# One refinement of the triangular inverse per group, and decay sums read from DRAM

## What was changed

- The sums of the log-decays within a chunk are taken once at the start, transposed, stored to DRAM, and read back for each group with one DMA that repeats the rows over all partitions; GpSimd masks them in place. The matmuls that formed them per group (D_0, D_1) and GpSimd's spread tables go.
- In place of a first solve, a product with B and a correction in every chunk, the inverse T of a group is refined once (R: B times T, with B as two half-precision parts; T: the inverse times that; VectorE adds), and a chunk has one solve.
- Queries are kept as they leave the convolution, in channel order; their norm enters at the output's own norm. The sums of squares of the queries and of the outputs are taken by GpSimd in halving steps.
- The pair level of the inverse, on the transposed side, is a product with a selection of the identity and a mask instead of eight transposes and a copy. The last level now forms both sides.
- All keys are scaled by 32, and all lists of order and the fill-in transposes (CLOCK_FILL) are new.

```diff
...
+            sp.wait_ge(rows_copied, 1)
+            sp.dma_start(g_store.rearrange("k c h i -> (c h) k i"), g_rows[:]).then_inc(g_stored, 16)
...
+            v.tensor_copy(g_sums[:], sums).then_inc(g_copied, 1)
+            dve.wait_ge(g_copied, 1)
+            v.tensor_tensor(tab_b[:].rearrange("p k c h -> p c k h"), by_head(beta_all[:]), by_head(g_sums[:]),
+                            ALU.subtract)
+            dve.wait_ge(g_turned, 1)
+            v.tensor_copy(g_rows[:].rearrange("p k i -> p (k i)"), psum[5][:, 0:KINDS * P]).then_inc(rows_copied, 1)
...
+            def load_decay(g):
+                wait(sp, kk_scaled, g - DECAY_SLOTS + 1)
+                wait(sp, m_ready, (g - DECAY_SLOTS + 1) // KINDS)
+                wait(sp, last_ready, g - DECAY_SLOTS + 1)
+                head, kind = g // KINDS, g % KINDS
+                rows = g_store[kind, :, head * REP:(head + 1) * REP, :].rearrange("c h i -> c (h i)")
+                sp.dma_start(decay[:, g % DECAY_SLOTS].rearrange("p (c h) i -> p c (h i)", h=REP),
+                             rows.unsqueeze(0).to_broadcast([P, CH, REP * P])).then_inc(decay_loaded[g % DECAY_SLOTS], 16)
+
...
-            def decay_sums(p):
...
-            def transpose_pairs(g):
-                wait(pe, pair_ready, g + 1)
-                wait_front_bank("B_t2", g)
+            def pair_columns(g):
+                wait(pe, b_rounded, g + 1)
+                wait(pe, inv_ready[LEVELS - 1], g)
                 for u in range(UNITS):
-                    last = nc.tensor.transpose(front[:].bitcast(F16)[:, u * P:(u + 1) * P], inv_h[:, g % 2, u, :],
-                                               consts["ident_h"][:])
-                last.then_inc(pair_T_done, 1)
+                    last = mm(bank_b[0][:, u * P // 2:(u + 1) * P // 2], b_h[:, g % 2, u, :],
+                              even_blocks(consts["ident_h"][:], 1), start=True, stop=True)
+                last.then_inc(pair_done, 1)
...
                     last.then_inc(inv_t_done[l].sem, 1)
-                    if l == LEVELS - 1:
-                        return
...
+            def times_inverse(p):
+
+                def emit(g):
+                    wait(pe, inv_ready[LEVELS - 1], g + 1)
+                    wait(pe, b_split, g + 1)
+                    wait_c_bank(f"R_{p}", g)
+                    for i in range(HALF):
+                        u = p * HALF + i
+                        out = c_bank(f"R_{p}", g)[:, i * P:(i + 1) * P]
+                        mm(out, b_h[:, g % 2, u, :], inv[:, g % 2, u, :], start=True, stop=False)
+                        last = mm(out, b_l[:, g % 2, u, :], inv[:, g % 2, u, :], start=False, stop=True)
+                    last.then_inc(bt_done, 1)
+                return emit
+
+            def inverse_times(p):
+
+                def emit(g):
+                    wait(pe, bt_rounded, 2 * g + p + 1)
+                    wait(pe, inv_t_ready[LEVELS - 1], g + 1)
+                    wait_c_bank(f"T_{p}", g)
+                    for i in range(HALF):
+                        u = p * HALF + i
+                        last = mm(c_bank(f"T_{p}", g)[:, i * P:(i + 1) * P], bt_h[:, u, :], inv_h[:, g % 2, u, :],
+                                  start=True, stop=True)
+                    last.then_inc(tbt_done, 1)
+                return emit
+
...
+            def solve(name):
+
                 def emit(on):
-                    for need in needs:
-                        n = updates(on.kind, on.n) if need is key_ready else on.n
-                        wait(pe, need[on.kind], n + 1)
+                    wait(pe, refined, 2 * on.g + on.pair + 1)
+                    wait(pe, r_ready[on.kind], on.n + 1)
                     wait_c_bank(name, on)
                     for h in range(REP):
-                        last = mm(c_bank(name, on)[:, h * P:(h + 1) * P], lhs_of(on, h), rhs[:, on.kind, h, :],
-                                  start=True, stop=True)
-                    last.then_inc(done[on.kind], 1)
-                return emit
-
-            def inv_t_of(on, h):
-                return inv_t[:, on.slot, on.c * REP + h, :]
-
-            def first_w(name):
-                product = unit_product(name, inv_t_of, resid_r, w0_done, r_rounded)
+                        last = mm(c_bank(name, on)[:, h * P:(h + 1) * P], inv_t[:, on.slot, on.c * REP + h, :],
+                                  resid[:, on.kind, h, :], start=True, stop=True)
+                    last.then_inc(w_done[on.kind], 1)
...
+            def query_squares(g):
+                head = g // KINDS
+                wait(act, tok_done[QUERY], head + 1)
+                wait(act, ssum_done[QUERY], head)
+                copy(flat(q_squares[:]), a_bank("A_t1", g)[:], ACT.Square).then_inc(q_squared, 1)
...
+                    wait(act, decay_masked, g + 1)
                     for i in range(HALF):
                         u = p * HALF + i
                         c = (g % KINDS) * CH + u // REP
-                        last = copy(decay[:, u, :], front[:, i * P:(i + 1) * P], ACT.Exp,
-                                    bias=tab_b[:, g // KINDS, c, u % REP:u % REP + 1])
+                        rows = decay[:, g % DECAY_SLOTS, u, :]
+                        last = copy(rows, rows, ACT.Exp, bias=tab_b[:, g // KINDS, c, u % REP:u % REP + 1])
...
-            def store_pairs(g):
-                wait(act, pair_T_done, g + 1)
-                wait(act, q_done[LEVELS - 1], g - 1)
-                copy(flat(inv[:, g % 2]), front[:].bitcast(F16), ACT.Copy).then_inc(pair_inv, 1)
...
-                    wait(act, (inv_done + [inv_t_done[-1]])[l], g + 1)
-                    if l < LEVELS - 1:
-                        copy(even_blocks(inv[:, g % 2], s), bank_b[0][:].rearrange(shaped, u=UNITS, s=s),
-                             ACT.Copy).then_inc(inv_ready[l].sem, 1)
-                    if l == LEVELS - 1:
-                        wait(act, cw_done[g % KINDS], reused(g // KINDS))
-                    new = inv_h[:, g % 2] if l < LEVELS - 1 else inv_t[:, g % SLOTS]
-                    copy(odd_blocks(new, s), bank_b[1][:].rearrange(shaped, u=UNITS, s=s),
+                    wait(act, inv_done[l], g + 1)
+                    copy(even_blocks(inv[:, g % 2], s), bank_b[0][:].rearrange(shaped, u=UNITS, s=s),
+                         ACT.Copy).then_inc(inv_ready[l].sem, 1)
+                    copy(odd_blocks(inv_h[:, g % 2], s), bank_b[1][:].rearrange(shaped, u=UNITS, s=s),
...
+            def round_products(p):
+
+                def emit(g):
+                    wait(act, bt_done, 2 * g + p + 1)
+                    wait(act, tbt_done, 2 * (g - 1) + p + 1)
+                    copy(flat(half(bt_h, p)), c_bank(f"R_{p}", g)[:], ACT.Copy).then_inc(bt_rounded, 1)
...
-            def output_square_sums(on):
+            def square_outputs(on):
                 wait(act, gated, on.m + 1)
-                wait(act, o_eps, on.m)
                 wait(act, out_done, on.m)
-                for u in range(HALF):
-                    last = copy(o_T[:, u, :], o_tok[:, u, :], ACT.Square, accum_out=o_sum[:, u:u + 1])
-                last.then_inc(o_summed, 1)
+                copy(flat(o_T[:]), flat(o_tok[:]), ACT.Square).then_inc(o_squared, 1)
 
...
+            def mask_pairs(g):
+                wait(dve, pair_done, g + 1)
+                wait(dve, bt_done, 2 * (g - 1))
+                mask = consts["pair_even"][:].rearrange("p (k s) -> p k s", s=1).unsqueeze(1)
+                nc.vector.tensor_tensor(even_blocks(inv[:, g % 2], 1),
+                                        bank_b[0][:].rearrange("p (u k s) -> p u k s", u=UNITS, s=1),
+                                        mask.to_broadcast([P, UNITS, P // 2, 1]), ALU.mult).then_inc(pair_inv, 1)
...
-            def residual(name):
-                def emit(on):
-                    wait(dve, bw_done[on.kind], on.n + 1)
-                    nc.vector.tensor_tensor(flat(resid_r[:, on.kind]), flat(resid[:, on.kind]),
-                                            c_bank(name, on)[:, 0:REP * P],
-                                            ALU.subtract).then_inc(resid_ready[on.kind], 1)
-                return emit
-
-            def correct(name):
-                def emit(on):
-                    wait(dve, cw_done[on.kind], on.n + 1)
-                    w = flat(w_val[:, on.kind])
-                    nc.vector.tensor_tensor(w, w, c_bank(name, on)[:, 0:REP * P],
-                                            ALU.add).then_inc(w_ready[on.kind], 1)
+                    for h in range(REP):
...
+            def refine(p):
+
+                def emit(g):
+                    wait(dve, tbt_done, 2 * g + p + 1)
+                    wait(dve, w_done[g % KINDS], reused(g // KINDS))
+                    nc.vector.scalar_tensor_tensor(
+                        flat(half(inv_t[:, g % SLOTS], p)), c_bank(f"T_{p}", g)[:], -0.5 / B_SCALE,
```

(122 more changed lines are left out.)

578 lines of the change are left out of this document (255 added, 323 removed).

## The program it belongs to

```python
q = _l2norm(q) * DK ** (-0.5)
k = _l2norm(k)
def step(S, inp):
    qt, kt, vt, gt, bt = inp
    S = S * jnp.exp(gt)[..., None, None]
    kv_mem = jnp.einsum('bhk,bhkv->bhv', kt, S)
    delta = (vt - kv_mem) * bt[..., None]
    S = S + kt[..., None] * delta[:, :, None, :]
    o = jnp.einsum('bhk,bhkv->bhv', qt, S)
    return (S, o)
gated = core * _silu(z)
gated = gated * jax.lax.rsqrt(jnp.mean(gated * gated, axis=-1, keepdims=True) + EPS) * norm_w
```

## Baseline

| | |
|---|---|
| time, median of 3 executions | 1156.53 us (1142.13 to 1271.2) |
| span of the profiled execution | 1141.1 us, slowest of 8 cores (1134.1 to 1141.1) |
| TensorE matmul busy | 1100.0 us, 96% |
| VectorE busy | 882.5 us, 77% |
| ScalarE busy | 878.5 us, 77% |
| GpSimd busy | 629.8 us, 55% |
| granted TensorE clock | 0.987 of full speed on the slowest core |
| DMA | 33.10 MB, mean 29 GB/s |
| the last 241 us (from 900 us on): TensorE busy | 223.15 us |

### One profiled run, no edit

The page is one execution under the profiler, slowest core; times in us unless marked ns, Lnnn a source line. Parts: engine busy times, 40 slices in busy tenths (PEclk is TensorE's granted clock), DMA queues, the critical chain, the costliest instruction groups (busy, mean ns, idle before and its releaser), DMA issues. The chain is left out here.

```text
span 1141.1 us, 30124 instructions; the slowest of 8 cores (1134.1 to 1141.1 us)
## 1 busy us (share of the span) xinstructions
PE 1100.0 (96%) x10633; PEld 977.6 (86%) x10633; DVE 882.5 (77%) x1957; ACT 878.5 (77%) x2369; POOL 629.8 (55%) x695
## 2 busy tenths in 40 slices
PE   8799999999999999999999999999999998799997
PEld 8677888989898989898988889898988887688887
DVE  2778889898989898989888988888888864444445
ACT  3399898989898989898989898998988863244441
POOL 3245456565655555555656565656555542278762
PEclk8899999999999999999999999999999999999999
DMA  2100000000000000000000000001000020133200
GB/s 73 47 6 20 16 6 18 27 20 21 20 20 20 25 16 25 16 24 16 25 16 26 15 25 16 25 15 30 11 11 12 10 76 1 50 117 125 98 1 19
DMA packets 38561, 33.10 MB, mean 29 GB/s; under 512 B 5264, under 2 KB 34192, under 8 KB 38416
## 3 DMA queue, kind: packets, MB, share of 16 engines
q1 hardware_dynamic: 37440, 31.08, 9.0%
q10 hardware_dynamic: 976, 0.10, 0.1%
HBM read 30.65 MB, written 0.52 MB: 27 GB/s over the span
## 5 line engine op out<-in xcount | busy, mean ns | idle before, releaser
L1390 DVE SCALAR_TENSOR_TENSOR at_conv<-bank,conv_w,at_conv 128x511 f32<-128x511 f32 x336 | 250.0, 744 | 5.0 <-ACT at_tail L1182 1.6
L660 PE MATMUL bank<-x_s,w_s 128*128 128x512 f32 (+1 forms) x768 | 197.0, 390 | 0.9 <-PEq L328 0.9
L660 PEld LDWEIGHTS bank<-x_s,w_s 128*128 128x128 f32 x768 | 131.9, 190 | 22.0 <-issue 1.1
L1614 POOL TENSOR_SCALAR_AFFINE_SELECT at_spread<-tab_g 128x1024 fp32r<-128x1024 f32 x64 | 76.1, 1188 | 61.3 <-PE bank L962 47.5
L1452 DVE TENSOR_TENSOR at_x_l<-bank,level_mask 128x512 f16<-128x512 f32 x128 | 88.0, 687 | 26.0 <-PE bank L1001 25.1
L1045 PE MATMUL bank<-at_resid_r,at_inv_t 128*128 128x128 f32 x512 | 104.7, 290 | 3.2 <-ACT at_resid_r L1301 1.6
L1271 ACT ACTIVATE at_inv<-bank 128x512 f16<-128x512 f32 x160 | 97.5, 610 | 11.7 <-PE bank L1019 9.6
L1629 POOL TENSOR_SCALAR_AFFINE_SELECT at_b_t<-at_b_t 128x1024 f32<-128x1024 f32 x32 | 40.0, 1251 | 117.3 <-DVE at_b_t L1425 117.3
L1653 POOL TENSOR_TENSOR at_k_dec<-at_k_tok,at_last_decay 128x256 f32<-128x256 f32 x112 | 68.4, 613 | 65.4 <-PE bank L1045 65.2
L1276 ACT ACTIVATE at_inv_h<-bank 128x512 f16<-128x512 f32 x160 | 97.6, 610 | 0.0
L1178 ACT ACTIVATE at_conv<-bank,conv_w 128x512 f32<-128x512 f32 x112 | 79.1, 706 | 19.8 <-PE bank L660 14.1
(11 more groups left out here) (200 smaller groups left out, 3100.3 us busy)
## 6 DMA issues: line engine op xcount, KB each, us to landing
w_raw<-in_w_proj SPq DMA_DIRECT2D x60, 128.0 KB, 2.5
moe_w_raw<-in_w SPq DMA_DIRECT2D x14, 512.0 KB, 5.3
at_w_o<-in_w_out SPq DMA_DIRECT2D x16, 256.0 KB, 3.3
w_raw<-in_w_proj SPq DMA_DIRECT2D x15, 256.0 KB, 3.1
moe_wo_raw<-in_wo SPq DMA_DIRECT2D x7, 512.0 KB, 6.4
w_raw_first<-in_w SPq DMA_DIRECT2D x2, 512.0 KB, 5.9
w_raw<-in_w_proj SPq DMA_DIRECT2D x1, 768.0 KB, 10.4
pre_x_pre<-in_x SPq DMA_DIRECT2D x1, 512.0 KB, 4.4
```

Of the source, the lines that this page charges most:

```text
L660: last = nc.tensor.matmul(out, w_s[:, a, kt, j * P:(j + 1) * P], x_s[:, b, kt, cols], start=(n == 0), stop=(n == KT * 3 - 1))
L1390: tap = nc.vector.scalar_tensor_tensor(rows, ahead, weight, rows, ALU.mult, ALU.add)
```

## Expected

The prediction took TensorE to bound the attention: it loses about 128 us net, is busy about 94% of the stretch, and some 85 us reach the end, 1141 - 85 = 1056 us, range 1020 to 1100.

## Measured

The kernel now needs 5.3% more time.

The kernel became slower: 1211.49 us as the median of 4 executions (1206.89 to 1212.33), against 1157.07 us before (1142.13 to 1271.2); the ratio is 1.0533 with a 95% interval of 1.0428 to 1.0639. The ratio, and every time of a changed version further down, leaves out disturbed executions, in which some cores ran at a lower granted clock and the kernel before took up to 1271 us. In two later sets of measurements the kernel before took 1142 us or close to it (1140.15 to 1144.8), so that the change costs some 69 us.

A forecast was written before the change was run, and what follows sets the result against it.

The forecast's parts named there:

- TensorE's sum decides, as long as the others stay below it: Attention: TensorE, busy 198.91 of 200 us in the steady stretch, sets the time while ScalarE, VectorE and GpSimd stay below it.
- TensorE loses about 128 us: TensorE in the attention: about 213 us of work removed, 59 and about 26 us added, net loss about 128 us.
- VectorE some 50 us less: VectorE drops two passes per chunk and gets a refinement and a mask: some 50 us less.
- ScalarE about as much or more: ScalarE should lose about as much as VectorE's some 50 us, or more.
- GpSimd perhaps 130 us more: GpSimd loses the spreading but gets the rest of B, masks and halving sums: perhaps 130 us more.
- the forecast's 680 us of ScalarE in the attention: ScalarE's expected work after the change, 680 us, beside TensorE 715, VectorE 700 and GpSimd 640.
- The way to the other side: GpSimd's serial halving sums and split of B become the slowest chain, starving TensorE until its clock falls: about 1185 us; slower 0.06.

## Afterwards

### Why the prediction was wrong

The prediction said 1056 us with a range of 1020 to 1100, and 0.88 for faster. The kernel came to 1211, 5% slower. The main cause: VectorE's instructions whose tensor inputs all lie in SBUF are held while GpSimd runs a wide one that reads SBUF, and the new lists let them meet. VectorE lost about 80.4 us this way in the attention, where the kernel before lost 5.4, and VectorE had come to lie on the chain of waits. With VectorE's short convolution ops alone moved to a PSUM source the changed kernel took 1157.1 us instead of 1211.5, and the same edit in the kernel before changed nothing (ratio 0.9999, within 0.1%). With two of GpSimd's instructions (the pair mask and the split of B) replaced by memsets that last as long and read nothing, it took 1171.3 us.

**"TensorE's sum decides, as long as the others stay below it": failed.** All others did stay below it by their busy time (GpSimd 142 of 200 us, VectorE 179, ScalarE 162, TensorE 185), and TensorE still waited 4.7 us in every head of 58.6, where it had waited 0.04 of 55.8. Its own share of a head, 53.8 us with the slower starts after waits, is 2 us less than before; the waits cost more than twice that. Each head's chain now goes through TensorE, ScalarE, VectorE and GpSimd. The step took busy time for the whole of an engine's load and left out that two engines can hold each other.

**"TensorE loses about 128 us": right in direction, twice too large.** The time was read from the busy column of the groups. For TensorE that column counts each matmul from start to end, and matmuls overlap: the groups of the kernel before add to 1422 us where the engine is busy 1100. These three rows of TensorE's timeline in the changed kernel show it:

```profile
586.84 0.39 PE L1080 MATMUL bank<-at_resid,at_inv_t 128*128 128x128 f32 x2
587.09 0.41 PE L1023 MATMUL bank<-at_inv_h,at_x_l 128*128 128x64 f16 x8
587.34 0.40 PE L1027 MATMUL bank<-at_x_l,at_inv_h 128*128 128x64 f16 x8
```

Eight matmuls whose mean is 195 ns take 0.41 us together, and the next eight start 0.25 us later. Measured from one matmul's end to the next where TensorE did not wait, a head cost 55.8 us before and 52.2 after, so 16 heads save 57 us, where 128 were forecast. The product with B cost 3.9 us a head and not 5.1 (81.4/16), the sums of decays 2.8 and not 4.9 (77.6/16). The two solves together had cost 3.5, less than the one in full f32 that replaces them, 3.9, where the prediction had 6.5 against 5.1. The refinement costs 2.9, the pair and last levels about 1.

**"VectorE some 50 us less": right for its work, wrong for its time.** Its busy time rose from 882.5 to 914.6 us. Take off the time by which its held ops were stretched in both (80.4 and 5.4) and it fell by 43.

**"ScalarE about as much or more", "GpSimd perhaps 130 us more": right.** ScalarE fell by 50.5 (the forecast's 680 us of ScalarE in the attention had assumed some 90), GpSimd rose by 147. What GpSimd's time costs others was missing: at 71% busy in the steady stretch it meets much more of VectorE's work than at 59%, and its halving sums, power and scaling stand in a row of over 5 us on the chain. With the split of B and the halving steps cut to a few columns the kernel took 1163.6 us, 48 less; by estimate some 30 of these are hold that went with them (54 and 39 us of hold taken away elsewhere gave 54 and 40 us of time), the other 18 GpSimd's own length. VectorE also holds GpSimd: its decay of the keys rose from 613 to 762 ns.

**The loads of the decay sums had no term at all.** They cost 24 us: 1187.8 us with tiny loads. Each is 512 KB from DRAM, lands after 13.4 us, and stands in the same queue as the weights; the 17 MB more are little as an average (41 GB/s against 29), but near the end of the attention GpSimd waited 25 us for them.

**The way to the other side** named GpSimd's halving sums and its split of B as the slowest chain, and 1185 us. The engine was the right one, with too small a chance (0.06), but the mechanism was only half right: not GpSimd's own length alone but what it holds. Of the two instructions named, the split of B holds VectorE for 21.7 us and the halving sums for only about 1; the largest holder, with 24.4 us, is the pair mask, which is no new work and had held it for about 1 before. TensorE's clock, which it also named, was 0.98 to 1.00 of full speed from 160 to 900 us; it was lower only near the start and the end (0.77 in the first 60 us, 0.83 before; 0.89 from 900 to 980 us).

With the short ops on PSUM, tiny loads and GpSimd's new work cut short, the kernel took 1111.6 us, 31 less than the kernel before. TensorE's gain is there, and the change as made pays more for it than it brings. What stays open: how the 48 us of GpSimd's new work really divide into its own time and its hold, and how much a different order of the same lists would give back; neither was run.

### What to carry to other kernels

Before work is moved to GpSimd, list the VectorE instructions that read no PSUM and ask which of them will meet it: here an op on three columns cost all that was left of a 2.17 us GpSimd instruction, and neither engine's share of busy time had shown it ahead. Where a VectorE op can take one of its inputs from PSUM, that alone can avoid the hold (591 to 209 ns for the one-column op). Read the price of a matmul from the distance of one end to the next, not from its group's busy time. And when the engine that was 99% busy is relieved, ask for the chain through all others at the new period: after this change no engine was over 93% busy in the steady stretch, and a head was longer than before.

### What the runs showed of the hardware

- A VectorE op of three columns took 1.44 us beside a GpSimd instruction of 2.17 us that read SBUF, and the longest such op 2.20 us. An op with a PSUM input kept its 0.73 us beside the same instruction.
- Memsets of GpSimd of 952 ns each held nothing: 58 ops of VectorE started under one, none was stretched.
- GpSimd's power on 4 columns, which also reads SBUF and takes 1.0 to 1.3 us, was not seen to hold either: in the kernel before, 7 VectorE ops without a PSUM input started with over 0.25 us of one left, and none was stretched by over 0.01 us. So the hold does not always last as long as GpSimd's instruction.
- The hold is mutual: 36 of 112 GpSimd instructions with a usual time of 0.61 us took 1.06 us, each behind a VectorE op without a PSUM input.
- A VectorE tensor-scalar op with a single SBUF input (f32, 256 columns) is held too: its mean rose from 286 to 570 ns. The Trainium skill, "SBUF — State Buffer", section "SBUF: two separate sides", names VectorE's 2-port performance modes as the other case of the lock; that this op ran in one isn't shown here.
- A matmul of 128 f32 columns took 286 to 290 ns from start to end but 112 ns from the end of the one before; of half-precision ones with 64 columns 29 ns, with 128 columns 56 ns.
- A load of 512 KB that repeats the same rows of DRAM over all partitions landed after 13.4 us (median), one of 1 KB after 2.6 us; loads of 128 KB issued among the large ones landed after 12.9 us, and after 2.8 us among the small ones.
